# First attention: the two key blocks of the probabilities are added on GpSimd ahead of the row sums, and two instruction orders change

### Which function is being tuned?

```python
q = rms_norm(linear(x, q_w, q_b), norm_q_w).reshape(B, L, NH, HD)      # 16 heads of 32
k = rms_norm(linear(ctx_img, k_img_w, k_img_b), norm_k_img_w).reshape(B, -1, NH, HD)
v = linear(ctx_img, v_img_w, v_img_b).reshape(B, -1, NH, HD)
...
scores = jnp.einsum('bqhd,bkhd->bhqk', q, k) * scale
probs = jax.nn.softmax(scores, axis=-1)
return jnp.einsum('bhqk,bkhd->bqhd', probs, v)
...
x = x + jnp.tanh(g_xattn[0]) * attention_out
```

### What was edited?

GpSimd adds the two key blocks of each group's exponentials into a buffer `both`, two instructions to a group (128x512 each), 64 instructions in all. `masses` then takes 4 matmuls for a group where it took 8 (the trace shows 16 records for these 8). The buffer `both` lies where staging data of the first weights was. The first two masses of a turn are no longer split around `turned_scores(i, 2)` and `weigh(i, 1)`, but stand behind them. ScalarE's exponentials wait for the adds of two groups earlier in place of the masses. ScalarE's `square_query(i + 1, 1)` moves from ahead of `exponentials(i, 2)` to behind it. GpSimd's program gets the adds of groups 0 and 1 ahead of `add_row`, and those of groups 2 and 3 behind `add_row` and ahead of `context_low`.

```diff
--- before.py
+++ after.py
@@ -458,6 +458,7 @@
         k_sum, q_sum = sb("k_sum", [P, TB]), sb("q_sum", [P, TB])
         junk = sb("junk", [P, D], BF16)
         raw_v = early_raw[:, :, :, :].rearrange("p a j s -> p (a j s)").rearrange("p (c n) -> p c n", c=C)
+        both = early_raw
         raw = prob[:, :, :, :, :].rearrange("p a j t s -> p a (j t s)").rearrange("p a (c n) -> p a c n", c=C)
         s_ps = handed.s_ps
         x_turned = early.x_bank.bitcast(F16).rearrange("p (c t q) -> p c t q", c=C, t=TB)
@@ -478,7 +479,7 @@
         xn_done, xt_hi_done, k_hat_done, q_hat_done = sem("xn_done"), sem("xt_hi_done"), sem("k_hat_done"), sem("q_hat_done")
         kt_hi_done, qt_hi_done, k_squared, q_squared = sem("kt_hi_done"), sem("qt_hi_done"), sem("k_squared"), sem("q_squared")
         s_ready, peak_done, st_ready, exp_done = sem("s_ready"), sem("peak_done"), sem("st_ready"), sem("exp_done")
-        mass_half, w_ready = sem("mass_half"), sem("w_ready")
+        halves_added, w_ready = sem("halves_added"), sem("w_ready")
         o_raw_done, o_hi_done, o_lo_done = sem("o_raw_done"), sem("o_hi_done"), sem("o_lo_done")
         row_added, x_done, kx_steps, q_steps, stats_done = (
             sem("row_added"), sem("x_done"), sem("kx_steps"), sem("q_steps"), sem("stats_done"))
@@ -625,6 +626,17 @@
                 pool.wait_ge(o_hi_done, 2 * i + h + 1)
                 pool.tensor_tensor(o_lo[:, 2 * h:2 * h + 2, :], o_f[:, :, :], f32(o_hi[:, 2 * h:2 * h + 2, :]),
                                    ALU.subtract).then_inc(o_lo_done, 1)
+
+            def add_halves(i, c):
+
+                n = C * i + c
+                if n >= 2:
+                    await_ready(pool, f"m{(n - 2) % C // 2}", (n - 2) // C)
+                for half in range(2):
+                    js = slice(2 * half, 2 * half + 2)
+                    pool.wait_ge(exp_done, 2 * n + half + 1)
+                    pool.tensor_tensor(both[:, n % 2, js, :], prob[:, n % 2, js, 0, :], prob[:, n % 2, js, 1, :],
+                                       ALU.add).then_inc(halves_added, 1)
 
             pool.memset(eps[:, :], RMS_EPS).then_inc(eps_done, 1)
             pool.memset(ones[:, :], 1.0)
@@ -662,8 +674,14 @@
                     pool.tensor_tensor(w_lo[WO][:, :, :], raw[:, 0], f32(w_hi[WO][:, :, :]), ALU.subtract).then_inc(w_lo_done[WO], 1)
                     pool.wait_ge(row_done, 2)
                     add_row(0)
+                if here(i):
+                    add_halves(i, 0)
+                    add_halves(i, 1)
                 if i >= -1 and here(i + 2):
                     add_row(i + 2)
+                if here(i):
+                    add_halves(i, 2)
+                    add_halves(i, 3)
                 if i >= 0 and here(i + 2):
                     context_low(i + 2)
                 if here(i):
@@ -785,20 +803,16 @@
                                        start=t == 0, stop=t == TB - 1)
                 mm.then_inc(w_ready, 1)
 
-            def masses(i, h, r):
+            def masses(i, h):
 
                 def emit(bank):
-                    n = C * i + 2 * h + r
-                    for t in range(TB):
+                    for r in range(2):
+                        n = C * i + 2 * h + r
+                        pe.wait_ge(halves_added, 2 * n + 2)
                         for j in range(4):
-                            mm = pe.matmul(bank[HD * j:HD * (j + 1), 0:SEQ], share[:, r, :], prob[:, n % 2, j, t, :],
-                                           start=r == 0 and t == 0, stop=r == 1 and t == TB - 1)
+                            mm = pe.matmul(bank[HD * j:HD * (j + 1), 0:SEQ], share[:, r, :], both[:, n % 2, j, :], start=r == 0, stop=r == 1)
                     return mm
-                if r == 0:
-                    pe.wait_ge(ring_free[use_of[f"m{h}", i] % BANKS], use_of[f"m{h}", i] // BANKS)
-                    emit(bank_of(f"m{h}", i)).then_inc(mass_half, 1)
-                else:
-                    use(f"m{h}", i, emit)
+                use(f"m{h}", i, emit)
 
             def inverses(i, h):
 
@@ -861,10 +875,9 @@
                 if i >= 0 and nxt:
                     queries(i + 1, 1)
                 if now:
-                    masses(i, 0, 0)
                     turned_scores(i, 2)
                     weigh(i, 1)
-                    masses(i, 0, 1)
+                    masses(i, 0)
                 if i >= 0 and nxt:
                     values(i + 1, 1)
                 if now:
@@ -884,8 +897,7 @@
                     turn_queries(i + 1, 0)
                     turn_queries(i + 1, 1)
                 if now:
-                    masses(i, 1, 0)
-                    masses(i, 1, 1)
+                    masses(i, 1)
                 if i == BATCH - 1:
                     pe.wait_ge(early.ident_done, 1)
                     early.turn_x(pe, 0, x_turned)
@@ -978,10 +990,7 @@
                     act.wait_ge(w_lo_done[WO], 1)
                 if n >= 2:
                     act.wait_ge(w_ready, n - 1)
-                    if c % 2 == 0:
-                        act.wait_ge(mass_half, n // 2)
-                    else:
-                        await_ready(act, f"m{(n - 2) % C // 2}", (n - 2) // C)
+                    act.wait_ge(halves_added, 2 * (n - 1))
                 for half in range(2):
                     js = slice(2 * half, 2 * half + 2)
                     act.activation(prob[:, n % 2, js], s_ps[:, js], ACT.Exp).then_inc(exp_done, 1)
@@ -1054,13 +1063,14 @@
                 if nxt:
                     square_query(i + 1, 0)
                 next_weights(i, 1)
+                if now:
+                    exponentials(i, 2)
                 if nxt:
                     square_query(i + 1, 1)
                 if i == -1:
                     context_high(i + 2)
                     next_weights(i, 2)
                 if now:
-                    exponentials(i, 2)
                     output_raw(i, 0)
                 if i >= 0:
                     next_weights(i, 2)
```

### What did one profiled run look like?

How to read it: one execution, slowest core, us unless ns; L and a number is a source line. 1 busy time by engine, 2 the same in 40 slices (tenths; PEclk the granted TensorE clock), 3 DMA queues, 4 the chain that set the end, 5 groups by cost and what they waited for, 6 DMA issues and landing times. The chain is left out here.

```text
span 2240.7 us, 43433 instructions
## 1 busy us (share of the span) xinstructions
PE 2155.5 (96%) x18048; PEld 1796.3 (80%) x18048; DVE 1315.1 (59%) x2315; ACT 1083.3 (48%) x1919; POOL 674.5 (30%) x684
## 2 busy tenths in 40 slices
PE   7998899899999999999999999999899999999996
PEld 5766666454589999999999999999777877899996
DVE  7776676689854445444544454444555455767774
ACT  5676533578744444333433343433455554325553
POOL 4111110356412221111111111211354544135663
PEclk9999999999999999999999999999999999999998
DMA  7444302100033232321223123221000000258996
GB/s 282 151 148 140 95 6 114 57 1 1 29 132 123 76 113 95 113 76 64 87 95 113 57 95 120 70 73 57 25 2 2 2 2 30 85 188 265 272 280 105
DMA packets 46931, 215.32 MB, mean 96 GB/s; under 512 B 6160, under 2 KB 6160, under 8 KB 32400
## 3 DMA queue, kind: packets, MB, share of 16 engines
q1 hardware_dynamic: 29968, 139.13, 17.3%
q0 software_dynamic: 16768, 73.41, 11.4%
HBM read 169.00 MB, written 43.52 MB: 95 GB/s over the span
## 5 line engine op out<-in xcount | busy, mean ns | idle before, releaser
L343 POOL TENSOR_TENSOR c_prob<-c_prob,c_inv_mass 128x512 f32<-128x512 f32 x128 | 130.4, 1037 | 353.2 <-DVE c_inv_mass L335 353.2
L325 ACT ACTIVATE c_prob<-abc_banks,c_neg_peak 128x256 f32<-128x256 f32 x256 | 117.7, 472 | 177.6 <-DVE c_neg_peak L317 177.6
L50 PE MATMUL abc_banks<-bc_xt,bc_wq_hi 128*128 128x256 f32 x512 | 147.7, 288 | 0.0
L50 PE MATMUL abc_banks<-c_ctx,c_wk_hi 128*128 128x256 f32 x512 | 146.6, 286 | 0.0
L51 PE MATMUL abc_banks<-bc_xt,bc_wq_hi 128*128 128x256 f32 x512 | 144.9, 283 | 0.0
L52 PE MATMUL abc_banks<-bc_xt,bc_wq_lo 128*128 128x256 f32 x512 | 144.8, 283 | 0.0
L51 PE MATMUL abc_banks<-c_ctx,c_wk_hi 128*128 128x256 f32 x512 | 143.7, 281 | 0.0
L52 PE MATMUL abc_banks<-c_ctx,c_wk_lo 128*128 128x256 f32 x512 | 143.7, 281 | 0.0
L238 PE MATMUL abc_banks<-ab_wq,b_xqt 128*128 128x512 bf16 x512 | 118.7, 383 | 4.2 <-DVE b_h L209 2.2
L2196 DVE TENSOR_TENSOR c_v_lo<-abc_banks,c_v_hi 128x512 fp32r<-128x512 f32 x64 | 44.2, 691 | 133.1 <-ACT c_v_hi L2112 133.1
L1932 POOL DMA_DIRECT2D c_ctx<-kept_scratch x24 | 13.2, 550 | 347.0 <-PE abc_banks L52 347.0
(11 more groups left out here) (590 smaller groups left out, 7223.4 us busy)
## 6 DMA issues: line engine op xcount, KB each, us to landing
x_res<-b_w SPq DMA_DIRECT2D x48, 512.0 KB, 4.7
bc_xt<-kept_scratch POOLq DMA_DIRECT2D x24, 1024.0 KB, 5.1
c_ctx<-kept_scratch POOLq DMA_DIRECT2D x24, 1024.0 KB, 5.2
e_raw<-e_w SPq DMA_DIRECT2D x15, 1536.0 KB
bc_raw<-c_w SPq DMA_DIRECT2D x16, 1024.0 KB, 4.9
h_res<-e_w SPq DMA_DIRECT2D x7, 1536.0 KB
kept_scratch<-bc_xt SPq DMA_DIRECT2D x8, 1024.0 KB, 3.8
kept_scratch<-c_ctx SPq DMA_DIRECT2D x8, 1024.0 KB, 4.0
```

What stands on the lines that cost most here:

```text
L50: pe.matmul(out, lhs[0], rhs[1], start=first, stop=False)
L325: ins = act.activation(self.prob[:, u % 2, j, :], self.s_ps[:, j, :], ACT.Exp, bias=self.neg_peak[:, u % 2, j:j + 1], accum_out=self.mass[ ...
L343: pool.tensor_tensor(part, part, self.inv_mass[:, u % 2, js].unsqueeze(2).to_broadcast([P, 2, SEQ]), ALU.mult).then_inc(self.prob_done, 1)
```

### What were the times without the change?

| What | Value |
|---|---|
| median of 3 runs | 2243.73 us (2242.27 to 2243.81) |
| the profiled execution: time, span | 2242.4 us, 2240.7 us |
| granted TensorE clock, mean of the span | 0.994 |
| busy over the span: TensorE, VectorE, ScalarE, GpSimd | 96%, 59%, 48%, 30% |
| one turn, from 273 us to 316 us: busy TensorE | 41.80 us |
| the same stretch: busy VectorE, ScalarE, GpSimd | 30.81 us, 14.99 us, 6.04 us |

### Faster or slower?

| What | Before | After |
|---|---|---|
| median, lowest to highest | 2243.77 us (2242.27 to 2246.0, 4 runs) | 2275.66 us (2274.67 to 2279.16, 4 runs) |
| the profiled execution: time, span | 2242.4 us, 2240.7 us | 2274.91 us, 2273.2 us |
| granted TensorE clock, mean of the span | 0.994 | 0.986 |
| busy TensorE, VectorE, GpSimd over the span | 2155.5, 1315.1, 674.5 us | 2149.9, 1354.5, 758.5 us |
| first matmul of the FFN's down projection, behind the first attention | 448.2 us | 479.8 us |

The account below looks back on a forecast made before the run. TensorE was taken to bound the first attention. Over seven full turns, 10 us gained by the halved sums and 13 us lost to late transposes made it 3 us slower: 2247 us, between 2231 and 2258 us.

Parts of the forecast that it names:

- The halved sums gain 1.4 us a turn on the path: First attention, TensorE: about 1.9 us of work goes per turn, 1.4 us on the path; half the last masses' saving becomes a wait.
- the 10 us that the prediction summed: First attention: the gain from the halved sums over seven full turns, 10 us.
- VectorE instructions that read SBUF alone wait for GpSimd: VectorE during GpSimd's row additions: a two-column instruction of 0.16 us takes 1.04 us, ending just as the GpSimd instruction ends.
- About 2 us of stall on the key side: VectorE's scaling of keys: the adds of group 1 or 2 fall on it and stall it about 2 us.
- About 2 us of stall on the query side: VectorE's ten-step chain of query scales: the adds of group 1 or 2 fall on it, about 2 us of stall.
- The chain starts about 2.4 us later, behind the third exponentials: VectorE's chain of query scales: it starts about 2.4 us later, behind ScalarE's third exponentials.
- The inversion of the first sums comes 4 to 5 us later: Inversion and the low part of the keys behind it: some 4 to 5 us later, against 1.6 to 2.9 us slack.
- 1.9 less 1.4 us: TensorE per turn: about 1.9 us lost since the next transposes need both banks, against 1.4 us gained by halved sums.
- The delay reaches TensorE by the inversion and the low part of the keys behind it, and by no other path: TensorE's next transposes need both banks, so the late inversion loses about 1.9 us a turn, 13 us in all.
- The stated way to the faster side: VectorE slips between adds, its delay within slack; saved matmuls stand, 2234 us. Chance of faster by over 0.2%: 0.37.

### Why the prediction had the direction and missed the size

The main cause: the 64 adds on GpSimd read SBUF while VectorE runs chains of tiny SBUF instructions, and each such step that meets an add waits for the end of a whole GpSimd instruction. Put alone into the kernel before, with no matmul reading their result, the adds took it from about 2244 to 2280.08 us (ratio 1.0146, 1.0114 to 1.0179). With the adds cut to 8 columns in the changed kernel, and all else as in the change, the last three turns of the first attention were 1.5 to 1.7 us faster than before the change. The change itself measured 2275.66 us, ratio 1.0138 (1.0124 to 1.0151), outside the predicted range of 2231 to 2258 us. The forecast time, 2247 us, has a loss of 3 us, and a slower kernel had a chance of 0.40, so the right direction says little.

A turn below is one of the seven full turns, about 46 us each; the first four also quantise weights on ScalarE. Of the added time, turns 5 and 6 took 13.7 us, the first four 17.4 us, and turn 7 gave 1.7 us back.

- The halved sums gain 1.4 us a turn on the path: right in the last three turns. With the adds cut, turn 5 took 44.90 us instead of 46.37 us, and TensorE waited about 0.5 us ahead of the scores. Over the whole stage the gain was smaller than the 10 us that the prediction summed: the next stage began its down projections only 4.5 us earlier (with a memset more ahead of the turns), and the turns in which weights are quantised gained nothing on balance.
- VectorE instructions that read SBUF alone wait for GpSimd: right, and the main cause. Before the change one two-column step in each of the first six turns took 1.04 to 1.24 us for 0.16 us.
- About 2 us of stall on the key side: right, 2.2 us in turn 5, though it fell on two steps of the key scales' chain (1.29 and 1.21 us) and not on the scaling of the keys.
- About 2 us of stall on the query side: this is the step that failed in turns 5 and 6. The prediction took the adds of one group, two instructions, as what the chain meets. In turn 5 the chain met six GpSimd instructions without a break: the second of the row additions, four adds, and the context's instruction of 2.35 us. Its first six steps took 1.24, 1.22, 1.20, 1.21, 1.19 and 2.26 us, and the chain took 9.50 us where it took 3.24 us. So the stall was 6.3 us more, not 2 us. In the first four turns the chain had only two or three slow steps, one of which it had before, and took 3.6 to 4.4 us.
- The chain starts about 2.4 us later, behind the third exponentials: in turn 5 it did start later, 18.26 us into the turn (290.07 less 271.81) against 16.07 us, but by the 2.2 us of the key chain's stall, and its gap behind VectorE's work was 0.79 us as before. In the first four turns the term is there: the chain stood 1.8 to 2.7 us for the second square in place of 0.8 to 0.9 us, and started 2.8 to 4.3 us later in all. It cost nothing that can be seen, since in turns 1 to 3 the later chain had one slow step fewer: with the square alone put back to its old place the kernel took 2277.26 us.
- The inversion of the first sums comes 4 to 5 us later: the prediction's own terms, 2, 2 and 2.4 us, add up to 6.4 us, and it gave no reason for the smaller figure. In the first four turns the inversion came 3.6 to 6.3 us later, and in turn 5 it came 8.45 us later, at 28.56 us of the turn against 20.11 us. TensorE there stood 6.84 us ahead of the second transpose of the keys, so only 1.6 us of the delay found slack. Turn 5 lost 6.5 us net, where the prediction has 0.5 us (1.9 less 1.4 us).
- The delay reaches TensorE by the inversion and the low part of the keys behind it, and by no other path: this failed in turns 2 and 3, and in part in turn 1. There the key chain's stall of 2.2 us also holds VectorE's work on the queries, ScalarE's squares wait for that, and ScalarE's last exponentials come late. In turn 2 ScalarE waited 3.74 us for VectorE in place of 1.48 us, TensorE waited 3.37 us for those exponentials in place of 0.82 us, and not at all for the inversion. In turn 1 it waited for both, 2.08 us for the exponentials in place of 0.46 us and 2.90 us for the inversion. With only the first half of the adds in the kernel before, TensorE already waited 2.75 us in turn 2, and the turn took 3.7 us more.
- The clock has no term in the prediction. In turn 5, after TensorE had stood idle from 295.42 us, its granted clock fell to 0.50 of full speed (1.2 GHz) and was back at 1.00 by 306 us, so matmuls behind the wait were slow as well. Over the seven turns the change's 3152 matmul records were busy for 315.01 us; with the adds cut to 8 columns the same number was busy for 305.15 us. That is 9.9 us of the 33.9 us between these two kernels' turns.
- The stated way to the faster side, that VectorE slips in between adds and stays in its slack, happened only where half of the adds were there. With only the half of the adds behind the row additions (groups 2 and 3 of the four groups of heads) the old kernel kept its time (ratio 0.9989, 0.9973 to 1.0006): in turn 5 the inversion came 2.1 us later, and no turn grew by more than 0.5 us. With only the half ahead of the row additions (groups 0 and 1) it lost about 9 us (ratio 1.004).

The prediction added the delays of two chains as if they were independent. The runs show that they aren't: the first delay decides how many GpSimd instructions the second chain meets. Turn 7 of the changed kernel agrees. No rows are added and no context is split in it, its query chain has two slow steps and takes 3.73 us, and it took 44.67 us (378.25 to 422.92), against 46.39 us before the change.

What stays open: how the loss of each turn with weights divides between the late exponentials, the inversion and the slower clock, and what turn 4 adds to them. In that turn the key chain met no add and TensorE waited 1.47 us for the inversion, but also longer for its first peak copy (8.04 us in place of 6.46 us) and for GpSimd's low part of the output (7.14 us in place of 4.46 us). With the adds cut to 8 columns these two waits were 7.07 and 6.78 us. Open too is whether another place of the adds, clear of both chains, would leave the gain standing; that was not tried.

### What carries over to other kernels?

Before work is moved to an idle GpSimd, list what VectorE does at those times, and count the dependent SBUF-only steps: each may cost one whole GpSimd instruction, so ten steps of 0.16 us can cost more than a large one. Then shift the chain by its first delay and count again, since a late chain meets the next GpSimd instructions too. Follow each delay down every engine that waits for it: here one stall of 2.2 us reached TensorE by the inversion in some turns and by ScalarE in others. If the work must run there, short instructions hold VectorE less (0.4 us a step instead of 1.2 us here), even though they keep GpSimd busy for longer: with four adds of 128 columns for each one of 512, the kernel took 2259.46 us in place of 2275.66 us.

### What did the runs show of the hardware that was not expected?

- With GpSimd instructions queued back to back, a waiting VectorE step still got in at each boundary, one step for each: steps ended within 0.1 us of the boundaries, 1.25 us apart, with adds of 512 columns, and followed each other by 0.42 us with adds of 128 columns. GpSimd was hardly slowed by it: its adds took 1.25 us each (4.99 us for four).
- A step on two columns waited for the end of the GpSimd instruction like a large one. A one-input tensor_scalar from SBUF waited as well (1.22 us for 0.17 us on two columns; 2.99 us for 0.88 us for two instructions of 512 columns). VectorE instructions with an operand in PSUM ran at full speed under a GpSimd add, in the kernel with only the last half of the adds: 0.63 us and 0.68 us for 512 columns, and 1.75 us for the reciprocal. Batch statistics did too (1.28 us for two in the changed kernel and before, the first of them under an add).
- The Trainium skill, "SBUF — State Buffer", section "Who interferes with whom", has a VectorE instruction with at most one SBUF input, outside the two-port modes, free of contention with GpSimd. By that rule, the trace agrees for the instructions with one operand in PSUM and one in SBUF.
